# The inverse root of a layer norm on GpSimd: one power instruction replaced by a seed and three Newton steps

## The diff under test

GpSimd no longer raises var to the power -0.5 in one instruction. It makes a first guess by integer arithmetic on the bits of var, and refines it in three Newton steps of four instructions each. The instruction that negates the mean now comes behind this. The three tiles that held -0.5, their fills and their semaphores are gone. VectorE, ScalarE and TensorE keep their instructions.

```diff
+RSQRT_SEED = 0x5f3759df
...
-        self.used, self.power, self.powered = used, sb("power", [P, TPS]), c.sem(f"{tag}_powered")
+        self.used = used
...
     def scale_and_shift(self, eng, chain, g):
 
         eng.wait_ge(self.stats_ready, TPS * (g + 1))
-        chain.step(eng.tensor_scalar(self.t[:], self.mean_var[:, :, 0], -1.0, None, ALU.mult))
         chain.link(eng.tensor_scalar(self.var[:], self.mean_var[:, :, 1], LN_EPS, None, ALU.add))
         if g:
             eng.wait_ge(self.used, g)
-        eng.wait_ge(self.powered, 1)
-        chain.link(eng.tensor_tensor(self.scale[:], self.var[:], self.power[:], ALU.pow))
+        inverse_root(eng, chain, self.var, self.scale, self.t)
+        chain.link(eng.tensor_scalar(self.t[:], self.mean_var[:, :, 0], -1.0, None, ALU.mult))
         eng.tensor_tensor(self.shift[:], self.t[:], self.scale[:], ALU.mult).then_inc(self.ready, 1)
+
+
+def inverse_root(eng, chain, v, r, t):
+
+    chain.link(eng.tensor_scalar(r[:].bitcast(I32), v[:].bitcast(I32), -0.5, float(RSQRT_SEED), ALU.mult, ALU.add))
+    for _ in range(3):
+        chain.link(eng.tensor_tensor(t[:], r[:], r[:], ALU.mult))
+        chain.link(eng.tensor_tensor(t[:], t[:], v[:], ALU.mult))
+        chain.link(eng.tensor_scalar(t[:], t[:], -0.5, 1.5, ALU.mult, ALU.add))
+        chain.link(eng.tensor_tensor(r[:], t[:], r[:], ALU.mult))
...
                 chain = Chain(pool, pool_own)
-                for norm in (before, turn, after):
-                    pool.memset(norm.affine.power[:], -0.5).then_inc(norm.affine.powered, 1)
                 before.affine.scale_and_shift(pool, chain, 1)
```

## The computation

```python
def _layernorm(x, axis=-1, eps=1e-05):
    m = jnp.mean(x, axis=axis, keepdims=True)
    v = jnp.var(x, axis=axis, keepdims=True)
    return (x - m) / jnp.sqrt(v + eps)

def _L1_ffn_ref(h_shard, w_gate_up, w_down):
    ...
    gate_up = jnp.einsum('bsh,oh->bso', h_shard, w_gate_up)
    gate, up = jnp.split(gate_up, 2, axis=-1)
    h = jax.nn.silu(gate) * up
    out = jnp.einsum('bsi,hi->bsh', h, w_down)
    return out

x = x + _layernorm(_L0_attn_ref(_layernorm(x, axis=-1), ...), axis=-1)
x = x + _layernorm(_L0_ffn_ref(_layernorm(x, axis=-1), ...), axis=-1)
x = x + _layernorm(_L1_attn_ref(_layernorm(x, axis=-1), ...), axis=-1)
x = x + _layernorm(_L1_ffn_ref(_layernorm(x, axis=-1), ...), axis=-1)
```

## Where the time went without the edit

| | |
|---|---|
| median of 3 runs | 1272.22 us (1272.02 to 1274.31) |
| the profiled execution | 1272.02 us, span 1270.2 us |
| mean granted TensorE clock | 0.946 |
| TensorE matmul busy | 1147.1 us, 90% |
| VectorE busy | 782.7 us, 62% |
| ScalarE busy | 508.9 us, 40% |
| GpSimd busy | 254.5 us, 20% |
| granted TensorE clock from 1115.5 to 1119 us, to 1123.4 us, to 1128 us (windows) | 0.74, 0.50, 0.94 |
| power operation of the `turn` norm, three calls (min, median, max) | 1036, 1036, 1264 ns |

### Its profile

One profiled execution on the slowest core, in us unless ns is written; L12 is line 12 of the kernel. 1 busy time (PEld: TensorE's weight loads), 2 busy tenths in 40 slices (PEclk: granted clock), 3 DMA queues, 4 the chain that ended last, 5 costly groups with the idle time before them and its releaser, 6 DMA issues. The chain is left out here.

```text
span 1270.2 us, 19632 instructions
## 1 busy us (share of the span) xinstructions
PE 1147.1 (90%) x6960; PEld 997.0 (78%) x6960; DVE 782.7 (62%) x1631; ACT 508.9 (40%) x941; POOL 254.5 (20%) x264
## 2 busy tenths in 40 slices
PE   5999999999999999999999858599996269889996
PEld 5988888998989898889989746477765267678886
DVE  5756757575665666574756776544437848686644
ACT  5674443344343434433444543122223344363322
POOL 1111101010110101010100100233327524122211
PEclk9999999999999999999999968799998568989999
DMA  4000001000000000010000070333333051100000
GB/s 141 9 1 34 10 1 42 0 33 8 0 33 8 0 33 8 0 41 0 1 1 1 1 263 21 106 111 108 106 101 102 14 160 38 45 1 1 18 17 34
DMA packets 30826, 52.42 MB, mean 41 GB/s; under 512 B 5712, under 2 KB 20016, under 8 KB 29488
## 3 DMA queue, kind: packets, MB, share of 16 engines
q1 hardware_dynamic: 26672, 40.91, 9.8%
q0 software_dynamic: 4096, 10.75, 3.3%
HBM read 36.70 MB, written 10.49 MB: 37 GB/s over the span
## 5 line engine op out<-in xcount | busy, mean ns | idle before, releaser
L619 POOL TENSOR_TENSOR linear_out_squares<-linear_out_squares,lin_sq 128x512 f32<-128x512 f32 x64 | 91.2, 1426 | 599.4 <-ACT lin_sq L520 596.5
L41 PE MATMUL lin_bank<-keep_xT_hi,lin_w_hi 128*128 128x512 f32 x384 | 155.1, 404 | 2.6 <-DVE keep_xT_lo L230 2.6
L575 DVE TENSOR_TENSOR lin_st<-lin_bank,lin_mask 128x512 f32<-128x512 f32 x64 | 44.3, 691 | 175.6 <-PE lin_bank L430 175.6
L42 PE MATMUL lin_bank<-keep_xT_lo,lin_w_hi 128*128 128x512 f32 x384 | 152.2, 396 | 0.0
L43 PE MATMUL lin_bank<-keep_xT_hi,lin_w_lo 128*128 128x512 f32 x384 | 152.0, 396 | 0.0
L516 ACT ACTIVATE lin_o<-lin_bank 128x512 f32<-128x512 f32 x64 | 38.3, 599 | 191.5 <-PE lin_bank L461 191.5
L457 PE MATMUL lin_bank<-lin_st,lin_v 128*128 128x128 f32 x512 | 94.0, 275 | 0.0
L461 PE MATMUL lin_bank<-lin_qd,lin_state 128*128 128x128 f32 x448 | 87.2, 276 | 0.0
L41 PEld LDWEIGHTS lin_bank<-keep_xT_hi,lin_w_hi 128*128 128x128 f32 x384 | 72.7, 189 | 17.9 <-issue 3.0
L43 PEld LDWEIGHTS lin_bank<-keep_xT_hi,lin_w_lo 128*128 128x128 f32 x384 | 72.3, 188 | 17.7
L42 PEld LDWEIGHTS lin_bank<-keep_xT_lo,lin_w_hi 128*128 128x128 f32 x384 | 72.6, 189 | 14.6
(11 more groups left out here) (355 smaller groups left out, 2818.3 us busy)
## 6 DMA issues: line engine op xcount, KB each, us to landing
lin_raw<-in_wp SPq DMA_DIRECT2D x8, 1024.0 KB, 4.8
sorted_y<-linear_out_acc SPq DMA_DIRECT2D x48, 128.0 KB, 2.1
experts_up_expert_up<-in_wgu SPq DMA_DIRECT2D x16, 352.0 KB, 7.5
experts_down<-in_wdn SPq DMA_DIRECT2D x16, 176.0 KB
keep_x<-in_x SPq DMA_DIRECT2D x4, 512.0 KB, 7.5
lin_raw_out<-in_wop SPq DMA_DIRECT2D x8, 256.0 KB, 2.6
tokens_x<-linear_out_acc SPq DMA_DIRECT2D x4, 512.0 KB, 9.3
linear_out_acc<-in_ffn_up SPq DMA_DIRECT2D x2, 1024.0 KB, 7.1
```

Of the source, the lines that this page charges most:

```text
L41: nc.tensor.matmul(out, lh, rh, start=first, stop=False, skip_group_check=skip)
L42: nc.tensor.matmul(out, lh, rl, start=False, stop=False, skip_group_check=skip)
L619: pool.tensor_tensor(part, part, sq[:, a, :], ALU.add).then_inc(squares_sb, 1)
```

## Expected

The prediction took TensorE to bound the feed-forward stage, with room on GpSimd. Its terms, 6 - 0.2 - 0.1 + 1.2 + 0.5 = 7.4 us of loss, gave 1279.6 us, between 1276.8 and 1284.0.

## On the chip

New time over old: 1.0135, so slower.

| | before | after |
|---|---|---|
| median (lowest to highest, runs) | 1273.26 us (1272.02 to 1274.55, 4) | 1290.64 us (1285.87 to 1294.50, 4) |
| the profiled execution, its span | 1272.02 us, 1270.2 us | 1289.32 us, 1287.5 us |
| mean granted TensorE clock | 0.946 | 0.941 |
| GpSimd busy | 254.5 us | 272.6 us |
| first transposes of the last stage to the end of the span | 154.35 us | 169.91 us |

The ratio is 1.0135, 95% interval 1.0115 to 1.0155: slower by 17.4 us by the medians. The median before is over four runs, one more than in the table ahead of the prediction. In the two profiled executions 15.6 us of the difference lie behind the stage's first transposes, at 1115.85 us before and 1117.59 us after.

The account below looks back on a forecast made before the run.

Parts of the forecast that it names:

- The price of a call: On GpSimd, thirteen chained instructions take 3.8 us; each of nine calls grows about 2.6 us, nearer 3 beside busy VectorE.
- The term for segment 0: At the transposes in segment 0, both calls' growths arrive: 2 x 3 = 6 us, less about 0.2.
- a stall of 2.5 us: Segment 0, first call, feeding ScalarE's apply: 0.4 us of slack against 3 us of growth.
- The step that failed: Later segments: transposes 0.6 us late in each of two segments, 1.2 us; the remaining calls count nothing.
- The first half: Turn norm's calls in later segments: 2.0 us of slack absorb most of 2.6, leaving 0.6 us in each of two.
- The second half: Remaining calls of later segments hold ScalarE, but SiLU has about 3 us to spare; counted as nothing.
- The clock: TensorE: a 3 us stall might bring back half speed for some microseconds, weighed at 0.5 us.
- the removed fills: Fills dropped with the power operation give back 0.1 us.
- The way to no slowdown: GpSimd's small chained instructions take about 0.1 us, thirteen cost 1.3 against 1.12 us; time stays 1272.5 us; same: chance 0.06.

## Review

### Why the prediction had the direction and missed the size

**The main cause.** Each of nine calls on GpSimd grew from 1.9 to about 5.0 us, and TensorE, which bounds the stage, ends up waiting for them in segments 0, 1 and 2, not in segment 0 alone. The forecast was a loss of 7.4 us; the measured loss was 17.4 us (1273.26 to 1290.64, ratio 1.0135). With the root back to one instruction on the path and thirteen equal instructions run where nobody waits, the kernel took 1273.80 us against 1273.85. With one Newton step in place of three, so that a call grew by 0.3 us, it took 1272.76. With the new root in the two calls of segment 0 alone it took 1281.34, in the seven others alone 1283.37: 7.5 and 9.5 us, which add up to 17.0. What makes the later calls dear is that the in-order queues hand the delay of one call on to the next: in the stage the seven later calls together cost 9.25 us, while two of them alone, those of the turn norm, cost 2.4 us.

**The price of a call was nearly right.** The forecast was 2.6 us in a quiet stretch, near 3 beside a busy VectorE. In the trace after, a small tensor_tensor follows at 0.28 us as estimated, and a small tensor_scalar at 0.28 to 0.36. In the later segments too each call has an instruction of 0.65 us or so where VectorE's subtraction with two operands in SBUF runs beside it, so the growth is 3.0 us there as well, not 2.6.

**The term for segment 0 was a little too large.** It forecast that both growths arrive at the first transposes inside the net (T1, those for segment 1), 5.8 us with the slack off. They did, and it was 4.9 us: the first call grew by 2.8 us and began 0.2 us sooner, the second by 2.6 us. TensorE waited 1.67 us for the first product of VectorE, where a stall of 2.5 us was forecast, and 3.37 us for the transposes; before, it waited 0.33 us in all.

**The step that failed is the later segments.** The forecast priced two calls of the turn norm at 0.6 us each and counted the calls of the other two norms as hidden, since SiLU had about 3 us to spare. The first half holds in kind: ScalarE's apply ended 2.0 us ahead of the transposes. With the new root in just those two turn calls, the stretch between the transposes for segments 1 and 2 (T1 to T2) and that between those for segments 2 and 3 (T2 to T3) grew by 1.1 and 1.2 us, where 0.6 each were forecast, the growth of 3.0 less the slack of 2.0. The second half does not: with all seven later calls changed the stage lost 9.25 us, so 7 us come only when the calls of the before and after norms are long too. No run made those calls long without the turn calls, so how the 7 us divide between them stays open. The slack was compared with the growth of one call only, as if each call began on time; the delay that the calls ahead hand on was put at nothing. The waits of the stage show what was left out (engine and line, waited for: us in total, times, longest). Before:

```profile
ACT ffn_silu L928 <- PE ffn_bank L43: 56.6, 24, 3.6
...
DVE ffn_h L942 <- PE ffn_bank L43: 28.6, 27, 1.6
...
ACT window_turn_z L804 <- POOL window_turn_shift L764: 9.1, 3, 4.6
...
ACT ffn_after_z L804 <- POOL ffn_after_shift L764: 4.9, 3, 2.2
...
ACT window_before_z L804 <- POOL window_before_shift L764: 4.5, 2, 2.2
```

After:

```profile
ACT ffn_silu L940 <- PE ffn_bank L43: 46.4, 18, 4.2
...
DVE ffn_h L954 <- ACT ffn_silu L940: 28.5, 7, 5.5
...
ACT window_turn_z L816 <- POOL window_turn_shift L766: 20.4, 3, 7.6
...
DVE ffn_h L954 <- PE ffn_bank L43: 15.1, 12, 2.3
ACT ffn_after_z L816 <- POOL ffn_after_shift L766: 14.4, 3, 5.3
ACT window_before_z L816 <- POOL window_before_shift L766: 14.1, 3, 6.4
```

ScalarE waits 48.9 us for GpSimd in place of 18.5. VectorE waits 28.5 us for SiLU, a row that before did not have at all: SiLU stands behind the apply in ScalarE's queue. Part of that only changed its name, since VectorE's wait for TensorE's bank at the same instruction fell from 28.6 to 15.1 us; together they grew by 15.0 us. Then it goes round. These are rows of segment 1, before:

```profile
1151.90 0.23 POOL L758 TENSOR_SCALAR window_before_t<-window_before_mean_var 128x4 f32<-128x4 f32 x1 [18.27 <-DVE window_before_mean_var L741]
...
1159.35 0.75 DVE L736 BATCH_NORM_STATS2 window_turn_stats<-keep_x 128x6 f32<-128x256 f32 x2
...
1164.59 0.23 POOL L758 TENSOR_SCALAR window_turn_t<-window_turn_mean_var 128x4 f32<-128x4 f32 x1 [6.17 <-DVE window_turn_mean_var L741]
```

After:

```profile
1160.07 0.23 POOL L761 TENSOR_SCALAR window_before_var<-window_before_mean_var 128x4 f32<-128x4 f32 x1 [19.80 <-DVE window_before_mean_var L744]
...
1165.08 2.08 ACT L816 ACTIVATE window_before_z<-keep_y,window_before_shift,window_before_scale 128x256 f32<-128x256 f32 x4 [5.27 <-POOL window_before_shift L766]
1167.06 1.19 ACT L940 ACTIVATE ffn_silu<-ffn_bank 128x512 f32<-128x512 f32 x2
...
1167.67 0.69 DVE L954 TENSOR_TENSOR ffn_h<-ffn_silu,ffn_bank 128x512 f32<-128x512 f32 x1 [4.41 <-ACT ffn_silu L940]
...
1170.56 0.75 DVE L739 BATCH_NORM_STATS2 window_turn_stats<-keep_x 128x6 f32<-128x256 f32 x2
```

In segment 1 the before norm's call starts at 1160.07 us (1151.90 before). Measured from that start, VectorE begins the statistics of the new x 3.0 us later than before (1170.56 against 1159.35), the turn call starts 1.6 us later (1174.39 against 1164.59) and ends 4.7 us later, its own growth added. Against 2.0 us of slack that makes 2.7 us, not 0.6. In the kernel with the seven later calls alone, where the clock stayed full between T1 and T2, that interval grew by just this, 34.82 to 37.53 us. From there to T3 the after norm's call joins in. It holds ScalarE, VectorE waits 3.21 us for SiLU until 1192.54, its statistics come late, and the before norm's call starts 17.71 us behind T2 in place of 16.03, 1.7 us later. From that call to T3 another 2.7 us are lost, as in the segment before. TensorE's waits on the way are 0.25, 1.38 and 2.11 us, 3.7 of the 4.4 us.

**A contention was missing, and its share is small.** VectorE's cast of h took 1.53 us in place of 0.43 five times, because the late SiLU moved it into GpSimd's 2.4 us add: the cast that began at 1168.39 ended at 1169.92, just behind the add's end at 1169.64. Before, the casts came near the add's end and took 0.53 us. The Trainium skill, "SBUF — State Buffer", section "Who interferes with whom", says that GpSimd and some VectorE instructions, casts among them, take one pair of ports for a whole instruction and that the loser fully blocks. The traces agree: all five stretched casts ended 0.28 to 0.30 us behind the end of an add, and with the add cut into four parts the same casts took 0.56 us. It won no time that the medians can show (1288.23 us, ratio to before 1.0091 with an interval of 1.0056 to 1.0127), since the four adds took 3.46 us in place of 2.40 and TensorE's wait for the transposes grew by 0.9 us. The stage was 2.4 us shorter in the one trace taken of it, 1.3 us of that for another place of the half clock.

**The clock was weighed too low.** The forecast gave 0.5 us to a return of the half clock. It came back twice, behind T1 after 3.37 us of idle and behind T3 after 2.11 us. In the kernel with the two calls of segment 0 alone, where no other wait falls into that interval, one spell cost 1.5 us, so two are an estimated 3 us of the 17. It is a follow-up of the waits: with one Newton step, where T1 to T2 took 34.69 us and T2 to T3 34.63, there is none in those segments. The length of an idle alone did not decide it in these runs: behind 2.11 us the clock fell once and stayed once.

**The sum** for the stage, by intervals: 4.9 up to T1, 4.3 to T2 (1.5 of it clock), 4.4 to T3, 1.9 to the end (about 1.5 of it clock), 15.6 us. Forecast were 5.7 up to T1 (5.8 less 0.1 for the removed fills), 0.6, 0.6, nothing behind T3, and 0.5 for the clock. The 1.8 us between 15.6 and the medians' 17.4 are not attributed; the start of the stage varies by more than that from execution to execution. The way to no slowdown that was named, small instructions at 0.1 us each, is ruled out by the 0.28 us in the trace. But a shorter and coarser form of the same root, one step at 2.2 us a call, did cost nothing that the runs show.

### What to carry to other kernels

A slack read from a trace holds for one delay at one place. Where every engine takes its work in order and a call's result comes back to the engine that starts the next call, follow a longer call once round the ring, through each queue that stands behind it, and subtract the slack once for the round, not once for each call. An engine that is 20% busy can still set the end: replacing one 1.04 us instruction by thirteen of 0.28 us cost 17 us here, while a growth of 0.3 us a call cost nothing measurable. Idle time that such a change puts on TensorE can come with a price of its own in clock, here 1.5 us a spell.

### What the runs showed of the hardware that was not expected

- VectorE's 128x512 cast, 0.43 us alone, took 1.53 us when it started 1.15 us into GpSimd's 2.40 us add, 0.84 us when it started 1.83 us into it (the kernel with one Newton step), and 0.56 us when the add was cut into four instructions. The four took 3.46 us beside the same VectorE work.
- GpSimd's small 128x4 instructions, 0.20 us alone, took 0.65 us or so once in eight of the nine calls: those that start about 0.10 us into VectorE's 0.69 us subtraction of two 128x512 SBUF operands (1175.88 against 1175.78, 1187.55 against 1187.45).
- The granted clock was 0.50 behind an idle of 3.37 us and behind one of 2.11 us, and stayed 1.00 behind another of 2.11 us in the same execution. With the adds cut in four it was 0.50 behind idles of 2.03 us and 2.98 us and stayed 1.00 behind one of 2.95 us.
